# Turning x1 at step 5 instead of step 7, with the row of maxima behind that step's products

**Profile.** How to read it: one execution, slowest core, us unless ns; L and a number is a source line. 1 busy time by engine, 2 the same in 40 slices (tenths; PEclk the granted TensorE clock), 3 DMA queues, 4 the chain that set the end, 5 groups by cost and what they waited for, 6 DMA issues and landing times.

```text
span 1718.8 us, 75109 instructions
## 1 busy us (share of the span) xinstructions
PE 1556.5 (91%) x32268; PEld 1204.4 (70%) x32268; DVE 1393.3 (81%) x5571; ACT 644.6 (38%) x1624; POOL 497.5 (29%) x573
## 2 busy tenths in 40 slices
PE   5634689999999999999999999999999999999986
PEld 2321267777777777777777777787777777778874
DVE  6887788888888888888888888888888888887654
ACT  5566233333333333333333333333333333333331
POOL 6774322222222222222222222222222222211000
PEclk9866799999999999999999999999999999999997
DMA  6744221122221111122111111112111112221000
GB/s 239 270 153 134 56 45 43 40 49 49 46 49 38 35 46 46 48 47 49 44 45 49 49 46 49 32 38 49 46 46 49 49 43 46 49 43 37 25 16 20
DMA packets 122444, 101.01 MB, mean 59 GB/s; under 512 B 91904, under 2 KB 92288, under 8 KB 121728
## 3 DMA queue, kind: packets, MB, share of 16 engines
q1 hardware_dynamic: 121824, 96.02, 20.9%
q10 hardware_dynamic: 288, 0.19, 0.0%
HBM read 58.43 MB, written 16.78 MB: 44 GB/s over the span
## 4 chain that ended last, share of the span: by engine, by line
PE 76%; DVE 15%; issue 3%; ACT 2%; DMA 2%; POOL 2%; SPq 0%; DVEq 0%; ACTq 0%; POOLq 0%
PE ps_rn_turn L1312 24%; PE ps_gi L1212 12%; PE ps_z L1312 10%; PE ps_down L1179 6%; PE ps_gate_up L1170 6%; PE ps_base L1221 4%; PE ps_gate_up L1160 4%; PE ps_base L1264 3%; PE ps_route L1221 3%; DVE fe L821 1%; POOL qfT L1028 1%; DVE gi L630 1%; DVE gi L628 1%; PE ps_rn_turn L1200 1%; DVE zn L806 1%
## 5 line engine op out<-in xcount | busy, mean ns | idle before, releaser
L1312 PEld LDWEIGHTS ps_rn_turn<-hT,whh 128*128 128x128 f16 x16320 | 435.0, 96 | 83.7 <-DVE hT L759 70.2
L1312 PE MATMUL ps_rn_turn<-hT,whh 128*128 128x32 f16 x16320 | 449.3, 176 | 44.5 <-DVE hT L759 44.1
L1046 POOL TENSOR_TENSOR qf<-f8c,fe 128x512 bf16<-128x512 bf16 x128 | 134.3, 1049 | 873.0 <-DVE f8c L838 873.0
L1212 PEld LDWEIGHTS ps_gi<-x1T,wih 128*128 128x128 f16 x4608 | 274.5, 98 | 38.2 <-issue 3.8
L1212 PE MATMUL ps_gi<-x1T,wih 128*128 128x128 f16 x4608 | 290.2, 220 | 1.7 <-ACT gi L574 1.7
L583 ACT ACTIVATE r_tanh<-r_pre,scale_half 128x64 f32<-128x64 f32 x256 | 89.0, 348 | 525.1 <-DVE r_pre L779 525.1
L1312 PE MATMUL ps_z<-hT,whh 128*128 128x32 f16 x8160 | 243.3, 176 | 0.0
L1312 PEld LDWEIGHTS ps_z<-hT,whh 128*128 128x128 f16 x8160 | 222.7, 96 | 0.0
L574 ACT ACTIVATE gi<-ps_gi,b_i,scale_x 128x128 f32<-128x128 f32 x384 | 144.7, 457 | 190.9 <-PE ps_gi L1212 190.8
L773 DVE TENSOR_TENSOR r_half<-ps_rn_turn,gi 128x64 f32<-128x64 f32 x256 | 56.2, 220 | 127.8 <-PE ps_rn_turn L1312 123.6
L585 ACT ACTIVATE z_tanh<-z_pre,scale_half 128x64 f32<-128x64 f32 x256 | 89.0, 348 | 155.8 <-DVE z_pre L789 155.8
(11 more groups left out here) (201 smaller groups left out, 2403.8 us busy)
## 6 DMA issues: line engine op xcount, KB each, us to landing
wih<-in_x_steps SPq DMA_DIRECT2D x32, 256.0 KB, 5.8
xin<-in_x_steps SPq DMA_DIRECT2D x32, 256.0 KB, 2.9
xres<-in_x_steps SPq DMA_DIRECT2D x32, 256.0 KB, 3.0
x_dram<-x SPq DMA_DIRECT2D x32, 256.0 KB, 2.3
x_in_bias<-x_dram SPq DMA_DIRECT2D x32, 256.0 KB, 2.8
out_rows<-y SPq DMA_DIRECT2D x32, 256.0 KB, 2.0
stage<-in_ffn_w SPq DMA_DIRECT2D x12, 512.0 KB, 3.9
sg_gs<-in_ffn_w SPq DMA_DIRECT2D x12, 512.0 KB, 3.9
```

The source lines that it names most:

```text
L1046: g.tensor_tensor(blocked(qf[:, :]), blocked(f8c[:, :]), spread(fe16[:, :]), ALU.mult).then_inc(qf_done, 1)
L1212: last = mm(ps_gi[:, j * P:(j + 1) * P], wih_parts[:, k, at:at + P], x1T[:, x, k, :], start=k + w + x == 0, stop=k == KD - 1 and w == 1)
L1312: last = mm(ps[:, (at + j) * 2 * B:(at + j + 1) * 2 * B], whh[:, k, u, gate * D + j * P:gate * D + (j + 1) * P], hx(t)[:, 2 * k:2 * k + 2, ...
```

**Starting point.**

| what | value |
|---|---|
| median of 3 runs | 1716.18 us (1714.53 to 1718.49) |
| the profiled execution, its own time | 1720.65 us |
| its span in the trace | 1718.8 us |
| TensorE matmul busy (PE) | 1556.5 us, 91% |
| VectorE busy (DVE) | 1393.3 us, 81% |
| ScalarE busy (ACT) | 644.6 us, 38% |
| GpSimd busy (POOL) | 497.5 us, 29% |
| mean granted TensorE clock | 0.96 |
| chain of waits, by engine | PE 76%, DVE 15%, issue 3%, ACT 2%, DMA 2%, POOL 2% |

**Reference program.**

```python
# 16 sequences of 256 steps, width 512
x  = x + ffn0(cond0(x))          # quantised gate/up/down FFN, 2048 wide
hs = gru(h0=cond_2048, x)        # gi = x @ W_ih + b_ih ; gh = h @ W_hh + b_hh, step after step
x  = x + ffn1(hs)                # base matmul, router (top 2 of 16 experts), low-rank experts

def cell(h, x):
    r = sigmoid(i_r + h_r); z = sigmoid(i_z + h_z)
    n = tanh(i_n + r * h_n)
    return (1 - z) * n + z * h
```

**Patch.**

`turn_x1(e)` moves from slot 7 to slot 5, behind the up and down products of that slot. `max_row(e, L)` stays in slot 5 and moves from the head of the slot's other work to just behind `turn_x1(e)`. Nothing else changes.

```diff
                 f, e, i, l = c + 3, c + 2, c + 1, c - 1
-                if E and s == 5:
-                    max_row(e, L)
                 if E and s == 7:
                     spread_scale(e, L)
...
                 if L and s == 6:
                     turn_wxa(l, E)
-                if E and s == 7:
-                    turn_x1(e)
                 if L and s == 0:
                     route(l, range(KD))
                 if E and s in (1, 3):
                     down(e, s // 2 + 2)
                 if F and s in (5, 7):
                     down(f, s // 2 - 2)
+                if E and s == 5:
+                    turn_x1(e)
+                    max_row(e, L)
                 if I and s < len(x_parts):
                     x_wih(i, *x_parts[s])
```

**Outcome.** New time over old: 0.9974, so close to no change.

| what | before | after |
|---|---|---|
| median | 1715.53 us (10 runs) | 1709.97 us (10 runs) |
| ratio after / before | | 0.9974, 95% interval 0.9965 to 0.9982 |
| the profiled execution, its span | 1718.8 us | 1711.0 us |
| PE busy | 1556.5 us | 1551.7 us |
| DVE busy | 1393.3 us | 1399.7 us |

The ratio is a gain of 4.5 us (3.1 to 6.0 us). The two medians lie 5.6 us apart, and the two traces 7.8 us, more than the interval holds.

A forecast was written before the change was run, and what follows sets the result against it. TensorE was taken to bound steady slots 5 and 7, so 30 tiles give about zero; the start gives 3.8 us: 1716.2 - 3.8 = 1712.4 us, range 1709.0 to 1716.8 us.

The forecast's parts named there:

- The wait of 2.73 us for the W_ih piece goes: At c = -2, ScalarE rounds its W_ih piece sooner behind the gate product, so VectorE's 2.73 us wait for it goes.
- The wait of 3.68 us for x1T falls to about 1.3 us, worth 0.8 us to TensorE: Start, x1T's high part: wait shrinks by turn and cold up product, 2.4 us for VectorE, about 0.8 us for TensorE.
- 3.8 us reach the GRU's first step: Start: 3.5 us where TensorE leads, 5.1 us where VectorE does; 3.8 us expected, as nothing else holds that stretch back.
- The steady tiles give about zero: Slots 5 and 7, 30 tiles: the turns cost TensorE the same 0.44 us in either slot, so about zero.
- The feared slower kernel: Slot 5 grows 0.44 us in 30 tiles, slot 7 gives nothing back: 1725.6 us; slower by over 0.2% had chance 0.08.
- a gap of up to 0.1 us in front of the matmul of the maxima: Steady tiles: a gap of up to 0.1 us before the maxima matmul may close; not counted.
- the earlier x1T releases nothing: Steady tiles, end of slot 7: x1T is ready some 1 us sooner but releases nothing that TensorE waits for.

**Why the prediction was right, and where a size was off.**

The median went from 1715.53 to 1709.97 us. The ratio was 0.9974 (0.9965 to 0.9982), or 4.5 us less, and in a second comparison of the same two kernels 0.9959 (0.9945 to 0.9973), or 7.0 us less (4.6 to 9.4). The forecast was 1712.4 us, 3.8 us less.

The main cause is at the start, before the GRU runs, and it is the new place of the matmul that puts the maxima in a row. It gave 3.6 us there. In the kernel before, at c = -2, TensorE stood 9.86 us in front of this matmul, which takes VectorE's maxima of x1, with the up, down and next gate products behind it; ScalarE's last piece of W_ih stood behind that gate, and VectorE waited 2.73 us for the piece. With the matmul behind up and down, only the gate product was still to do when the maxima came. Moved alone, it cut the time from that matmul to the GRU's first step from 37.1 or 37.2 us (two traces) to 33.6 us, and the kernel's ratio was 0.9973 (0.9960 to 0.9986). With the new order in the two tiles ahead of the GRU alone, the ratio was 0.9965 (0.9949 to 0.9981), which is the whole gain within the intervals. The start does not hold all of the second comparison's 7.0 us, whose traces differ there by 3.9 us.

**The wait of 2.73 us for the W_ih piece goes: right.** It is gone in both traces of the changed kernel and with the matmul of the maxima moved alone, and with the turn of x1 moved alone it stays (3.42 us).

**The wait of 3.68 us for x1T falls to about 1.3 us, worth 0.8 us to TensorE: right for VectorE, mis-sized for TensorE.** It fell to 1.26 us. But the start with both moves took 33.2 us in one trace and 34.6 us in the other, against 33.6 us with the matmul of the maxima moved alone. Against that single trace the turn gained 0.4 us in one and lost 1.0 us in the other, where 0.8 us of gain had been forecast. The difference between the two is TensorE's clock. In the slower trace the down and gate products behind the scale's matmul still ran at a granted clock of 0.50 (1.2 GHz), which came up to 1.00 (2.4 GHz) 5.7 us after that matmul; in the other it came up after 3.0 us, within the down product. The engine had stood still for 5.48 us ahead of that matmul in both. The Trainium skill says on the page "TensorE: Matmul & The Clock Gate", section "What's actually happening", that the point at which the clock comes up varies from run to run, since the gate does not start afresh with the kernel; the two traces of one program agree that it varies. The page puts the variation at half a microsecond either way; here the two returns lie 2.7 us apart and the start 1.4 us, so the measurement decides.

**3.8 us reach the GRU's first step: right within what the runs show, in part by luck.** It was 2.6 us in the first pair of traces (37.22 to 34.59 us) and 3.9 us in the second (37.07 to 33.18 us). At c = -1, TensorE had waited 0.4 to 0.5 us for the maxima as well, and that went too; the forecast had no term for it. That gain made up for the turn, which gave 0.4 us at best where 0.8 us had been forecast, so the sum came out nearer than its terms.

**The steady tiles give about zero: right for a usual tile, missed for a few.** Slot 5 grew from 5.75 to 6.17 us, slot 7 shrank from 6.57 to 6.14 us, and a tile stayed at 46.48 us. The feared slower kernel, in which slot 7 gives nothing back, didn't come: the state in slot 7 is ready 1.3 us ahead of its use. But two things lie beside that sum. The forecast allowed for a gap of up to 0.1 us in front of the matmul of the maxima. In one tile (c = 20) VectorE's maxima were 0.31 us late, and the kernel before lost 0.35 us there; the same 0.35 us was lost in all four traces in which the matmul of the maxima stands at the head of slot 5 from c = 0 on (two of the kernel before, one with the new order ahead of the GRU alone, one with the turn moved alone), and in none of the four with that matmul behind the down product. And in both traces of the kernel before, and with the matmul of the maxima moved alone, one or two slots 3 (of c = 2, or of c = 2 and 14) ran in part at 1.2 GHz and took 1.3 to 1.6 us more each. The forecast also said that the earlier x1T releases nothing. In slot 0 of c = 29, where TensorE does wait for the state, that slot was 0.16 to 0.19 us shorter in the four traces with x1 turned at slot 5.

Whether the move of the turn causes those slots to go is open. All four traces in which x1 is turned at slot 5 from c = 0 on lack them, and so the 28 steady tiles took 1301.1 to 1301.7 us there against 1303.6 to 1304.6 us in three of the four others. But the fourth, with the new order ahead of the GRU alone, turns x1 at slot 7 and lacks them as well (1301.9 us), and one of the two came and went between two traces of the kernel before. In c = 29 or 30, four of the eight traces have one slot at 1.2 GHz that took 1.0 to 1.6 us more, and one of these four turns x1 at slot 5 (the new order from c = 0 on). So the order alone does not decide where such slots lie. With the turn moved alone the ratio was 0.9981 (0.9966 to 0.9995) and the start only 0.15 us shorter; such slots could make up the rest, but no run shows that they do. With the new order from c = 0 on it was 0.999 (0.9978 to 1.0002), which leaves it undecided. The last 23 slots took from 115.6 to 118.3 us over the eight traces. The slots at 1.2 GHz are a part of that, and the rest was not told apart.

**What to carry to other kernels.**

A matmul that waits for a small result holds back everything behind it on an engine that works in program order. Put independent products ahead of it. Look for such a wait first in a stretch where the waiting engine is not the bottleneck, since there it may feed the engine that is. Moving work between two slots that the same engine fills does not change their sum: 0.43 us went from one to the other here and the tile stayed at 46.48 us. A gain of a few microseconds in a trace is to be cut into stretches by the starts of a repeated row before it is believed, since here 7.8 us between two traces held 4.0 us in three slots at the low clock and 0.5 us ahead of the change, against 2.6 us at the start.

**What the runs showed of the hardware.**

TensorE's clock fell to 1.2 GHz without a long wait ahead of it. The window below is slot 2 of c = 2 in the second trace of the kernel before. TensorE is busy for 4.84 of 6.00 us at full clock, with 1.16 us of idle time in one piece at its end. From there it was busy without a gap. The granted clock is still 1.00 up to 342.00 us, and 0.50 from 342.10 us.

```profile
334.30:340.30 6.00, 4.84 (x128) 4.19 (x126) 4.06 (x19) 3.19 (x9) 2.54 (x2) 1.00 0.02 4
```

The fall cost 1.3 us. It came in slot 3 of c = 2 in three traces of two kernels (two of the kernel before, one with the matmul of the maxima moved alone) and not in the other five, though TensorE's wait ahead of that slot was 1.15 to 1.17 us in all eight. The wait of 0.89 or 0.90 us ahead of slot 3 of c = 14 was the same in all eight too, and the clock fell behind it in two. So the wait beside it does not decide whether the clock falls, and the order of the work does not either, as two traces of the kernel before differ at c = 14. What decides it is not shown.
